# Weights split in whole row chunks through two double-size buffers, and the receptance sigmoid written as exp, add and reciprocal

## The diff under test

There are two parts. The weight phase takes whole chunks of 128x1024 through two buffers, instead of slices of 128x512 through four; its buffers are laid over `vth` and `vtl` in another way, with other resource names, and there are 56 steps of load, split and two stores instead of 112. And the sigmoid of `r` becomes `1 / (1 + exp(-x))`: an exp on ScalarE, then an add and a reciprocal on VectorE, in place in `T`.

```diff
-    wstg = [nc.alloc_sbuf_tensor_at("wstg%d" % i, [128, 512], F32, offset=_vthA + 2048 * i)
-            for i in range(4)]
...
-    WSTG_R = [["wstg%d" % i, "vth%d" % i] for i in range(4)]
-    WHIB_R = [["whib0", "vth4"], ["whib1", "vth4"], ["whib2", "vtl2"], ["whib3", "vtl2"]]
-    WLOB_R = [["wlob0", "vtl3"], ["wlob1", "vtl3"], ["wlob2", "vtl4"], ["wlob3", "vtl4"]]
+    wstg = [nc.alloc_sbuf_tensor_at("wstg%d" % i, [128, 1024], F32, offset=_vthA + 4096 * i)
+            for i in range(2)]
+    whib = [nc.alloc_sbuf_tensor_at("whib%d" % i, [128, 1024], BF16, offset=_vtlA + 4096 + 4096 * i)
+            for i in range(2)]
+    wlob = [nc.alloc_sbuf_tensor_at("wlob0", [128, 1024], BF16, offset=_vtlA + 6144),
+            nc.alloc_sbuf_tensor_at("wlob1", [128, 1024], BF16, offset=_vthA + 8192)]
+    WSTG_R = [["wstg0", "vth0", "vth1"], ["wstg1", "vth2", "vth3"]]
+    WHIB_R = [["whib0", "vtl2"], ["whib1", "vtl4"]]
+    WLOB_R = [["wlob0", "vtl3"], ["wlob1", "vth4"]]
...
-    def wsplit_slice(w, si):
...
+    def wsplit_chunk(w, ci):
+        wsb = wstg[ci % 2]
+        hib, lob = whib[ci % 2], wlob[ci % 2]
+        sres, hres_, lres = WSTG_R[ci % 2], WHIB_R[ci % 2], WLOB_R[ci % 2]
+        st("sync", lambda s, _w=w, _ci=ci, _d=wsb: s.dma_start(
+            out=_d[:, :], in_=w_d[_w][_ci * 128:(_ci + 1) * 128, :]),
+           w=sres, dma=True, note="Wld %s c%d" % (w, ci))
         st("scalar", lambda s, _o=hib, _i=wsb: s.copy(out=_o[:, :], in_=_i[:, :]),
-           r=sres, w=hres_, note="Wsp hi %s s%d" % (w, si))
+           r=sres, w=hres_, note="Wsp hi %s c%d" % (w, ci))
...
-                   s.activation(out=chs(T, _dj, a, b), in_=_bank[:, 0:HALF], func=AF.Sigmoid),
-                   r=[bres], w=["T%d" % hh], note=lbl + " sig%d" % dj)
+                   s.activation(out=chs(T, _dj, a, b), in_=_bank[:, 0:HALF], func=AF.Exp,
+                                bias=0.0, scale=none1[:, :]),
+                   r=[bres, "consts"], w=["T%d" % hh], note=lbl + " rexp%d" % dj)
+                st("vector", lambda v, _dj=dj:
+                   v.tensor_scalar(out=chs(T, _dj, a, b), in0=chs(T, _dj, a, b),
+                                   scalar1=1.0, scalar2=None, op0=ALU.add),
+                   r=["T%d" % hh], w=["T%d" % hh], note=lbl + " radd%d" % dj)
+                st("vector", lambda v, _dj=dj:
+                   v.reciprocal(out=chs(T, _dj, a, b), in_=chs(T, _dj, a, b)),
+                   r=["T%d" % hh], w=["T%d" % hh], note=lbl + " rrec%d" % dj)
```

More of the change, by code:

```diff
@@ L219, in build_nc @@
     nb12 = A("nb12", [128, 1], F32)
+    none1 = A("none1", [128, 1], F32)
     PA = nc.alloc_psum_tensor
@@ L325, in init_v @@
         v.memset(nb12[:, :], -12.0)
+        v.memset(none1[:, :], -1.0)
         for t in gp + sb + pv + [misc, bca]:
@@ L344, in build_nc @@
        r=["bv32", "bvh"], w=["bvl"])
-    _wl_ctr = [0]
-    def wsplit_slice(w, si):
[L349 to L358, removed]
+    def wsplit_chunk(w, ci):
[5 more added lines that the diff above has]
+           w=sres, dma=True, note="Wld %s c%d" % (w, ci))
@@ L367, in wsplit_slice @@
-        st("gpsimd", lambda s, _w=w, _l=lob, _c0=c0: s.dma_start(
-            out=sc_d[_w][:, NCH * E + _c0:NCH * E + _c0 + 512], in_=_l[:, :]),
-           r=lres, w=["sc_%s_%d" % (w, 16 + si)], dma=True, note="Wst %s l s%d" % (w, si))
+           r=sres + hres_, w=lres, note="Wsp lo %s c%d" % (w, ci))
+        st("gpsimd", lambda s, _w=w, _h=hib, _ci=ci: s.dma_start(
+            out=sc_d[_w][:, _ci * E:(_ci + 1) * E], in_=_h[:, :]),
+           r=hres_, w=["sc_%s_%d" % (w, ci)], dma=True, note="Wst %s h c%d" % (w, ci))
@@ L371, in build_nc @@
+        st("gpsimd", lambda s, _w=w, _l=lob, _ci=ci: s.dma_start(
+            out=sc_d[_w][:, NCH * E + _ci * E:NCH * E + (_ci + 1) * E], in_=_l[:, :]),
+           r=lres, w=["sc_%s_%d" % (w, 8 + ci)], dma=True, note="Wst %s l c%d" % (w, ci))
     phaseW_groups = []
     for w in WNAMES:
-        for c in range(NCH):
-            phaseW_groups.append(capture(lambda _w=w, _c=c: (wsplit_slice(_w, 2 * _c),
-                                                            wsplit_slice(_w, 2 * _c + 1))))
+        for ci in range(NCH):
+            phaseW_groups.append(capture(wsplit_chunk, w, ci))
@@ L384, in load_use @@
         st("gpsimd", lambda s, _w=w, _slot=slot: s.dma_start(out=_slot[:, :], in_=sc_d[_w]),
-           r=["sc_%s_%d" % (w, j) for j in range(32)],
+           r=["sc_%s_%d" % (w, j) for j in range(16)],
            w=[sname + "_hi", sname + "_lo"], dma=True, note="use-ld " + w)
```

## The program it belongs to

```python
def ffn(x):                      # T tokens x 1024 channels
    x_prev = shift_by_one_token(x)
    xr = mu_r * x + (1 - mu_r) * x_prev
    xk = mu_k * x + (1 - mu_k) * x_prev
    r = sigmoid(xr @ W_r.T)
    k = square(relu(xk @ W_k.T))
    return r * (k @ W_v.T)

x = x + 0.5 * ffn(layernorm(x))
x = x + attention(layernorm(x))          # 16 heads, chunked local mask, Wq, Wk, Wv, Wo
x = x + 0.5 * ffn(layernorm(x))          # same W_r, W_k, W_v
```

## The kernel as it stood

| quantity | value |
|---|---|
| time, median of 2 runs | 4650.41 us (4569.15 to 4731.66) |
| time of the profiled execution | 4563.54 us |
| its span on the slowest core | 4561.8 us |
| TensorE matmul busy | 3411.4 us (75%) |
| VectorE busy | 1479.4 us (32%) |
| ScalarE busy | 922.0 us (20%) |
| mean granted TensorE clock, share of full | 0.751 |
| first matmul that uses a split weight | 453.63 us |
| the 77 us from 360 to 437 us: TensorE busy | 0.00 us |
| the same 77 us: DMA share, rate | 0.48, 155 GB/s |

### Its profile

The page is one execution under the profiler, slowest core; times in us unless marked ns, Lnnn a source line. Parts: engine busy times, 40 slices in busy tenths (PEclk is TensorE's granted clock), DMA queues, the critical chain, the costliest instruction groups (busy, mean ns, idle before and its releaser), DMA issues.

```text
span 4561.7 us, 71614 instructions; the slowest of 8 cores (4537.8 to 4561.8 us)
## 1 busy us (share of the span) xinstructions
PE 3411.4 (75%) x27228; PEld 2298.0 (50%) x27248; DVE 1479.4 (32%) x2993; ACT 922.0 (20%) x2025; POOL 346.2 (8%) x524
## 2 busy tenths in 40 slices
PE   0000698999667788999677689999777689999868
PEld 0000565565455565465455465465455465466546
DVE  2222232333423222333533222333432322333441
ACT  1211311111232311111232211111232221111231
POOL 2233100000111100000111000000010100000020
PEclk6555899666688889665688889665678789766679
DMA  4445110100112121000012211000011211000011
GB/s 144 140 141 166 59 75 38 39 2 2 39 73 67 49 110 39 39 2 2 15 61 74 78 75 74 39 2 2 1 75 57 96 74 75 39 2 2 1 75 56
DMA packets 58626, 250.68 MB, mean 55 GB/s; under 512 B 15281, under 2 KB 31665, under 8 KB 53170
## 3 DMA queue, kind: packets, MB, share of 16 engines
q0 software_dynamic: 16512, 197.15, 11.2%
q1 hardware_dynamic: 41778, 48.96, 3.8%
HBM read 208.33 MB, written 37.75 MB: 54 GB/s over the span
## 4 chain that ended last, share of the span: by engine, by line
PE 65%; DMA 11%; DVE 10%; issue 6%; ACT 5%; POOL 1%; DVEq 0%; ACTq 0%; POOLq 0%; SPq 0%
PE gp L546 21%; PE sb L546 12%; PE sb L691 6%; PE pv L785 6%; PE misc L752 5%; PE sb L688 3%; PE misc L426 2%; DMA wsl<-sc_wfv 2%; PE sb L625 2%; PE gp L625 2%; PE misc L459 2%; DVE bfBl L450 2%; ACT bfBh L448 2%; PE bca L769 2%; DMA y<-X 2%
## 5 line engine op out<-in xcount | busy, mean ns | idle before, releaser
L546 PE MATMUL gp<-bfAh,wsl 128*128 128x280 bf16 x2048 | 384.9, 290 | 270.6 <-DMA wsl<-sc_wfr 193.6
L546 PE MATMUL gp<-bfAl,wsl 128*128 128x280 bf16 (+2 forms) x2048 | 540.4, 275 | 0.0
L546 PE MATMUL sb<-bfAh,wsl 128*128 128x280 bf16 x2048 | 384.2, 290 | 84.1 <-DMA wsl<-sc_wfv 56.4
L546 PEld LDWEIGHTS gp<-bfAh,wsl 128*128 128x128 bf16 x2048 | 203.2, 100 | 328.3 <-issue 279.7
L546 PE MATMUL sb<-bfAl,wsl 128*128 128x280 bf16 x1280 | 368.1, 288 | 0.0
L546 PE MATMUL gp<-T,wsl 128*128 128x256 bf16 (+2 forms) x2048 | 309.2, 265 | 16.8 <-DMA wsl<-sc_wq 12.1
L688 PE MATMUL sb<-msb,idt 128*128 128x128 bf16 x832 | 229.2, 276 | 94.8 <-DVE qbl L660 63.0
L546 PEld LDWEIGHTS sb<-bfAh,wsl 128*128 128x128 bf16 x2048 | 203.2, 100 | 140.8 <-issue 92.2
L707 DVE TENSOR_TENSOR el<-e 128x384 bf16<-128x384 f32 (+1 forms) x160 | 80.8, 505 | 522.1 <-ACT e L702 522.1
L459 PE MATMUL misc<-bfBh,onem 128*1 128x280 bf16 x192 | 76.5, 405 | 220.2 <-DVE bfBl L450 102.9
L546 PE MATMUL sb<-bfBh,wsl 128*128 128x280 bf16 x1024 | 193.3, 291 | 59.4 <-ACT katmp L572 59.4
(11 more groups left out here) (177 smaller groups left out, 6578.0 us busy)
## 6 DMA issues: line engine op xcount, KB each, us to landing
wsl<-sc_wfr POOLq DMA_DIRECT2D x8, 4096.0 KB, 15.5
wsl<-sc_wfk POOLq DMA_DIRECT2D x8, 4096.0 KB, 16.8
wsl<-sc_wfv POOLq DMA_DIRECT2D x8, 4096.0 KB, 13.0
wsl<-sc_wak POOLq DMA_DIRECT2D x4, 4096.0 KB, 13.5
wsl<-sc_wav POOLq DMA_DIRECT2D x4, 4096.0 KB, 14.6
wsl<-sc_wq POOLq DMA_DIRECT2D x4, 4096.0 KB, 14.0
wsl<-sc_wo POOLq DMA_DIRECT2D x4, 4096.0 KB, 14.0
X<-x SPq DMA_DIRECT2D x8, 1120.0 KB, 5.6
```

Source lines behind the costliest of these rows:

```text
L546: ins = t.matmul(out_ap, wap(slot, reg, ci, d0, dn), rhs, start=first, stop=(ci == NCH - 1 and j == 2))
```

## Forecast, written ahead of the run

Up to 437 us the weight phase was taken to bound the kernel, TensorE waiting for split weights. Terms -134 + 18 - 19 = -135 us from 4563.5 gave a forecast of 4435 us, range 4360 to 4535 us.

## Timing with the edit

The kernel now needs 3.0% less time.

| | before | changed |
|---|---|---|
| ratio of the times | 1 | 0.9699, 95% interval 0.9653 to 0.9744 |
| time, median of all runs | 4599.57 us (10) | 4462.53 us (12) |
| time of the profiled execution | 4563.54 us | 4411.03 us |
| span, slowest core | 4561.8 us | 4409.2 us |
| span, median of the cores | 4551.6 us | 4400.1 us |

The change makes the kernel 3.0% faster. The medians mix in runs in which some cores had a lower clock; the ratio leaves those out. The two rows ahead of the last one split the result: the weight phase, up to the issue of that load, is 165.3 us shorter, and all that follows takes 13.0 us more.

A forecast was written before the change was run, and what follows sets the result against it.

The forecast's parts named there:

- The main cause: Weight phase: each 6.8 us beat waits for a neighbour's high-part store, because buffers share resource names; private names end that.
- the weight term: Weight phase up to 437 us: 56 beats falling from 6.8 to 4.4 us take 134 us off the path.
- the beat: Weight phase: two buffers' round of load, cast, subtraction and hand-over takes 8.3 us for two chunks; 4.4 us a chunk taken.
- The term for the reciprocals: Sigmoid of r on VectorE: 1.9 us each, mostly hidden; 2.3 us x 8 = 18 us added before the mean's broadcast copy.
- The term for the table loads: ScalarE: about 31 loads of 1.28 us go; the 15 ahead of Ln, on the normalisation chain, save 19 us.
- the sigmoid part: Sigmoid of r as exp, add and reciprocal: 18 us added for reciprocals, 19 us saved by table loads.

## Looking back

### Why the prediction was right, and which of its terms were not

The time came out as forecast: 135 us less was predicted, and 3.0% of 4563.5 us is 137. In the profiled executions the median core gained about 151 us: 165.3 us in the weight phase, less 13.0 us after it (medians, which need not add exactly). The forecast had 134 us for the first and a gain of 1 us for the second. So both terms were off, in opposite directions, by 31 and 14 us, and that the sum lies so near is in part luck.

**The main cause was named rightly.** The prediction held that the weight phase moved at 6.8 us a beat because two staging buffers shared a resource name, so that the cast of one slice waited until its neighbour's store had landed. It did. In the kernel before, 56 casts waited 316 us in all for a high-part store. With nothing changed but the names of the high-part and low-part buffers, and slices as small as before, the first load of split weights was issued at 247.6 us instead of 433.0, and the kernel took 0.9598 of its time. With the large chunks but shared names, and ScalarE's sigmoid, the load was issued at 396.9 us and the ratio was 0.9926. The gain of the change is the end of a false dependency. The larger transfers are not what pays: alone they brought 36 us of the 165, and where each buffer has its own name, two buffers of double size are 18 to 20 us slower than four small ones (265.9 and 267.7 against 247.6 us). From 60 to 100 us they kept the DMA engines 0.84 busy, the four small ones 0.94. Whether it is the number of the buffers or their size that does this was not tested.

On how long such a store takes, the high-part stores of 128 KB that the casts waited for took 2.4 to 4.1 us from issue to landing (medians by matrix, 20 to 400 us), beside loads and other stores in flight. The formula of the Trainium skill, in "DMA: Bandwidth & Descriptors", section "Anatomy of one DMA — SWDGE (gpsimd) path", about 2.0 us plus the bytes at 436 GB/s, gives an estimate of 2.3 us for 128 KB; where they differ, the measurement decides. The same section puts down a DMA's fixed part mostly to the receipt that its last byte has landed; no run here takes the time apart.

**The size of the weight term was too small: 134 us against 165.3.** The step that failed is the beat. The prediction put the round of load, cast and subtraction for two chunks at 8.3 us, and yet took 4.4 us a chunk. The traces have a 5.3 us load, 1.04 and 1.23 us of work, and 4.03 us a chunk, 8.06 for two: the round was right, and the addition to it was not needed. At 56 beats that makes (6.8 - 4.03) x 56 = 155 us. The remaining 10 us were not traced to a cause. From the first cast to the last the kernel before took 415.7 us, 7.49 per beat over 55.5 beats, 0.69 above the bare beat, together 38 us; the changed one took 246.4 us over 55, 4.48, 0.45 above it, 25 us (slowest cores). So some 13 us beyond the bare beat went as well. It is not that the woven normalisation and mixing take less time, for the two long gaps that they make between casts stayed as long: 13.2 and 21.8 us before, 14.2 and 22.8 us after. Here is the second, before and then after:

```profile
329.86 0.62 ACT L359 CAST whib<-wstg 128x512 bf16<-128x512 f32 x1 [5.86 <-DMA sc_wav<-whib]
351.65 0.61 ACT L359 CAST whib<-wstg 128x512 bf16<-128x512 f32 x1
```

```profile
200.51 1.04 ACT L353 CAST whib<-wstg 128x1024 bf16<-128x1024 f32 x1 [2.27 <-DMA wstg<-wav]
223.34 1.99 ACT L353 CAST whib<-wstg 128x1024 bf16<-128x1024 f32 x2
```

**The term for the reciprocals was right in mechanism, and its size of 18 us lies within what was measured, 10 to 19 us.** The prediction had 1.9 us a reciprocal, most of them behind matmuls, and 18 us on the path, 2.3 us in each of the eight FFNs, ahead of the copy of the broadcast mean. The trace has 1903 ns a reciprocal. VectorE's timeline shows the copy queued behind two blocks' reciprocals, first in the kernel before (core 0):

```profile
3324.09 0.44 DVE L430 COPY m<-misc 1x280 f32<-1x280 f32 x1 [15.44 <-PE misc L426]
3330.58 0.45 DVE L434 COPY mb_sb<-bca 128x280 f32<-128x280 f32 x1 [6.05 <-PE bca L432]
3331.13 2.49 DVE L437 TENSOR_TENSOR T<-X,mb_sb 128x2240 f32<-128x2240 f32 x1
```

The same place in the changed kernel:

```profile
3181.06 0.44 DVE L423 COPY m<-misc 1x280 f32<-1x280 f32 x1 [0.36 <-PE misc L419]
3184.62 0.31 DVE L566 TENSOR_SCALAR T<-T 128x280 f32<-128x280 f32 x1 [3.12 <-ACT T L562]
3185.03 1.90 DVE L570 RECIPROCAL T<-T 128x280 f32<-128x280 f32 x1
3187.68 0.31 DVE L566 TENSOR_SCALAR T<-T 128x280 f32<-128x280 f32 x1 [0.75 <-ACT T L562]
3188.09 1.90 DVE L570 RECIPROCAL T<-T 128x280 f32<-128x280 f32 x1
3189.91 0.39 DVE L427 COPY mb_sb<-bca 128x280 f32<-128x280 f32 x1
3190.40 2.49 DVE L430 TENSOR_TENSOR T<-X,mb_sb 128x2240 f32<-128x2240 f32 x1
```

From one copy to the next it is 6.49 us before and 8.85 after, 2.36 us more. Adds start 3.06 us apart. TensorE feels it where the matmuls of the variance wait for their operands. The waits (total us, times, longest us), with ScalarE's sigmoid on the new weight phase:

```profile
PE misc L452 <- ACT T L562: 58.7, 8, 7.6
```

and in the changed kernel:

```profile
PE misc L452 <- DVE T L566: 77.2, 8, 10.0
```

That is 18.5 us in eight waits, on the slowest cores; on the old weight phase the same waits went from 57.8 to 77.4 us. The stretch from the load of the second FFN matrix to that of the third, summed over the eight FFNs, did not grow by as much everywhere. It took 10.1 us more with the new sigmoid on the new weight phase (917.5 against 907.4 us), 12.2 us more than in a kernel that leaves out the add and the reciprocal, and 19.0 us more with the new sigmoid on the old weight phase. Why the same code costs 9 us less behind the new weight phase was not settled. The granted clock in these stretches was 0.848 in the changed kernel, but 0.844 where ScalarE's sigmoid was put back, and 0.842 with the old weight phase and the new sigmoid, against 0.850 before; this may make the first difference too small and the last too large.

**The term for the table loads failed: 19 us were booked, and about 2 us came, no more than the scatter.** The step was that the 15 loads ahead of Ln lie on the normalisation chain. They do, but in the woven half the chain has slack there. The kernel before, timeline of the same FFN on the same core:

```profile
3347.64 1.28 ACT L466 ACT_TABLE_LOAD   x1 [4.22 <-DVE v L464]
3348.94 0.53 ACT L466 ACTIVATE v<-v,epsap 1x280 f32<-1x280 f32 x1
3349.55 0.53 ACT L469 ACTIVATE v<-v,nhalf 1x280 f32<-1x280 f32 x1
...
3352.77 0.73 PE L472 MATMUL bca<-v,onecf 1*128 1x280 f32 x2
...
3354.49 0.45 DVE L579 TENSOR_TENSOR bfAl<-katmp,bfAh 128x280 bf16<-128x280 f32 x1 [2.29 <-ACT bfAh L577]
3354.97 0.45 DVE L474 COPY mb_sb<-bca 128x280 f32<-128x280 f32 x1
```

The exp of `v` is done at 3350.08 us, and the matmul that broadcasts it starts at 3352.77, because two blocks of projection `k` stand ahead of it in TensorE's queue; the copy behind it then waits in VectorE's queue for the second block's `bfAl`. TensorE came to this matmul 2.7 us after its operand was ready, so an operand that is ready 1.28 us sooner brings nothing. Where only exp took the sigmoid's place, with no add and no reciprocal, all 31 loads were gone and the stretches fell by 2.1 us, from 907.4 to 905.3; kernels with the same code in them lie 2.5 us apart. The whole time behind the weight phase fell by 8.8 us, with 8.5 us between kernels of the same code, so that a few us for the loads outside the stretches are not excluded. The Trainium skill, "ScalarE: Activation LUTs", section "What ACT_TABLE_LOAD costs", has 1283 ns for the load, with which the trace agrees (1283 ns), and a drain of 1380 ns beside it, which no run here shows by itself; 15 times both would be 40 us by its figures, an estimate that the runs don't bear out where the engine has slack.

So the sigmoid part was forecast to gain 1 us and cost 10 to 19 us in the stretches, by the two pairs of kernels that differ in it alone. The change would probably be faster without it: the same chunks with ScalarE's sigmoid took 0.9645 of the time before (0.9618 to 0.9671), against 0.9699 (0.9653 to 0.9744), though the intervals overlap.

### What to carry to other kernels

When a pipeline's beat ends in the same wait each time, look at which buffer's transfer is awaited: a cast that waits for the store of its neighbour, and not of its own buffer, points to a dependency that is tracked more coarsely than the data. Mend the names before the sizes; here small pieces in four buffers then filled the DMA engines better (0.94) than large ones in two (0.84). And a cost or a saving on an engine counts only if the next consumer in the in-order queues is waiting for it: of 19 us booked for table loads hardly any showed, while 244 us of reciprocals showed as 10 to 19 us.

### What the runs showed that was not expected

- The same 256 KB loads that took 3.8 us at a DMA share of 0.5 took about 5.0 us at 0.94, with own names. The weight phase was the shortest of all there, 247.6 us: each load was slower, but 297 GB/s were moved against 158 (60 to 100 us).
- A reciprocal on VectorE took 1903 ns for 280 columns, where the add on as many took 306 ns, on the same tile and in the same place.
